# The first rest of a lookup tile on DVE, exponentials five chunks later, the steps behind them respaced

### What does this kernel compute?

```python
B, T, D = (2, 512, 192)
S, R, M, K = (8, 16, 64, 4)
H, G = (32, 64)

z = jnp.einsum('nd,sdr->nsr', xf, P)
scores = jnp.einsum('nsr,smr->nsm', z, C)
topv, topi = jax.lax.top_k(scores, K)
w = jax.nn.softmax(topv, axis=-1)
...
h = jax.nn.gelu(jnp.einsum('nsr,nskrh->nskh', z, W1g) + b1g)
yl = jnp.einsum('nskh,nskhr->nskr', h, W2g) + b2g
comb = jnp.einsum('nskr,nsk->nsr', yl, w)
comb = comb.reshape(xf.shape[0], S * R)
out = jax.nn.gelu(comb @ G1 + g1b) @ G2 + g2b
```

### What does the change do?

The exponentials of a tile go from chunk 72 to 77 and the masks from 72 to 76. The first rest goes from GpSimd's queue to DVE's. Normalize comes at chunk 79 instead of 76, the two rests at 81 and 83 instead of 78 and 80, the transposes at 87 and 90 instead of 83 and 86, the copies at 91 and 94 instead of 87 and 90, the store at 94 instead of 90. From one lookup tile to the next these steps now move 8 chunks instead of 9, and the scores, maxima and marks 17 chunks instead of 16.

```diff
-    SCORES, SCORES_COPY, MAX, MARK0, MARK1, DIFF, GAP = 3, 7, 6, 11, 16, 18, 16
-    EXP, MASK, MASK_GAP, GAP2 = 72, 72, 1, 9
-    NORM, R1, R2, TA, CA, TB, CB, STORE = 76, 78, 80, 83, 87, 86, 90, 90
+    SCORES, SCORES_COPY, MAX, MARK0, MARK1, DIFF, GAP = 3, 7, 6, 11, 16, 18, 17
+    EXP, MASK, MASK_GAP, GAP2 = 77, 76, 1, 8
+    NORM, R1, R2, TA, CA, TB, CB, STORE = 79, 81, 83, 87, 91, 90, 94, 94
...
                     if i is not None:
                         normalize(pool, i)
-                    i = due(t, m, R1, GAP2)
-                    if i is not None:
-                        first_rest(pool, i)
                     i = due(t, m, R2, GAP2)
                     if i is not None:
                         second_rest(pool, i)
...
                     i = due(t, m, MASK, MASK_GAP)
                     if i is not None:
                         mask(i)
+                    i = due(t, m, R1, GAP2)
+                    if i is not None:
+                        first_rest(dve, i)
```

### What does the profiler show before the change?

The page is one execution under the profiler, slowest core; times in us unless marked ns, Lnnn a source line. Parts: engine busy times, 40 slices in busy tenths (PEclk is TensorE's granted clock), DMA queues, the critical chain, the costliest instruction groups (busy, mean ns, idle before and its releaser), DMA issues. The chain is left out here.

```text
span 1641.5 us, 25633 instructions
## 1 busy us (share of the span) xinstructions
PE 1393.2 (85%) x9667; PEld 822.9 (50%) x9667; DVE 792.5 (48%) x1928; ACT 553.9 (34%) x928; POOL 519.6 (32%) x594
## 2 busy tenths in 40 slices
PE   1988899999898885999997669884979989798898
PEld 0642577777376774888886235432332233232232
DVE  3333345555447411222221465555857768577575
ACT  0222333432231010111111110024766767666665
POOL 3710000100200366322222131133464545645443
PEclk9985579999589887999999569856989999898999
DMA  9400000000230033553455125015435244252542
GB/s 220 91 1 1 1 2 3 2 2 2 52 112 9 3 93 87 121 126 97 99 124 124 33 58 63 0 52 138 97 72 144 63 136 111 71 145 62 147 98 61
DMA packets 86270, 119.98 MB, mean 73 GB/s; under 512 B 30368, under 2 KB 76304, under 8 KB 84256
## 3 DMA queue, kind: packets, MB, share of 16 engines
q1 hardware_dynamic: 75591, 106.47, 26.4%
q0 software_dynamic: 8192, 6.98, 2.6%
q10 hardware_dynamic: 2364, 4.89, 1.2%
HBM read 100.33 MB, written 17.97 MB: 72 GB/s over the span
## 5 line engine op out<-in xcount | busy, mean ns | idle before, releaser
L1940 DVE TENSOR_TENSOR space<-space,st_p_w 128x448 f32<-128x448 f32 (+1 forms) x480 | 281.3, 606 | 163.6 <-PE st_p_w L2052 119.2
L1826 ACT ACTIVATE space<-st_p_h 128x896 f32<-128x896 f32 (+1 forms) x320 | 275.0, 895 | 162.0 <-PE st_p_h L2039 118.1
L1754 POOL TENSOR_TENSOR space<-space 128x448 f32<-128x448 f32 (+1 forms) x160 | 177.3, 1109 | 249.8 <-PE st_p_c L2078 90.2
L2052 PE MATMUL st_p_w<-st_wts,sel 96*128 96x448 bf16 (+1 forms) x480 | 174.1, 363 | 19.8 <-DVE space L1940 14.0
L2039 PE MATMUL st_p_h<-st_zmov,w1mov 99*128 99x448 bf16 (+1 forms) x640 | 177.0, 359 | 11.8 <-ACT space L1826 9.2
L2078 PE MATMUL st_p_c<-space,st_w 128*32 128x448 f32 (+1 forms) x1280 | 160.3, 562 | 14.4 <-POOL space L1754 13.5
L2052 PEld LDWEIGHTS st_p_w<-st_wts,sel 96*128 96x128 bf16 x480 | 46.7, 97 | 203.5 <-DVE space L1940 157.0
L1182 POOL DMA_INDIRECT y<-ex_yo,index x48 | 72.3, 1507 | 178.0 <-DVE ex_yo L1222 144.0
L1200 ACT ACTIVATE ex_sg<-ex_p_g 128x272 f32<-128x272 f32 x96 | 38.2, 397 | 260.2 <-PE ex_p_u L1255 260.2
L1264 PE MATMUL ex_p_y<-space,ex_hid 128*91 128x192 f32 (+1 forms) x576 | 99.6, 332 | 27.6 <-DVE ex_yo L1222 19.4
L1217 DVE TENSOR_TENSOR ex_hid<-ex_sg,ex_p_u 128x272 f32<-128x272 f32 x96 | 42.0, 438 | 153.3 <-ACT ex_sg L1200 153.3
(11 more groups left out here) (313 smaller groups left out, 2220.5 us busy)
## 6 DMA issues: line engine op xcount, KB each, us to landing
space<-wf SPq DMA_DIRECT2D x128, 224.0 KB, 3.7
space<-in_we_gu SPq DMA_DIRECT2D x16, 1152.0 KB, 7.6
space<-in_we_d SPq DMA_DIRECT2D x16, 576.0 KB, 9.1
space<-wf SPq DMA_DIRECT2D x32, 192.0 KB, 3.3
wt<-st_wT SPq DMA_DIRECT2D x17, 288.0 KB, 2.8
st_wts<-wt SPq DMA_DIRECT2D x24, 168.0 KB, 3.1
w1mov<-w_parts SPq DMA_DIRECT2D x6, 512.0 KB
st_zmov<-z_parts SPq DMA_DIRECT2D x24, 112.0 KB, 4.2
```

Of the source, the lines that this page charges most:

```text
L1754: pool.tensor_tensor(hw[4 * at % 8][:, 0:width(t)], g[2 * at % 3][:, 0, 0:width(t)], wb[at % 4][:, 0:width(t)], ALU.mult).then_inc(s_hwp, 1)
L1826: act.activation(g[at % 3][:, :, 0:width(t)], p_h[at % 2][:, :, 0:width(t)], ACT.Gelu_apprx_tanh).then_inc(s_g, 1)
L1940: dve.tensor_tensor(hw[at % 8][:, 0:width(t)], g[at // 2 % 3][:, m % 2, 0:width(t)], p_w[(by_dve(quad, x) - 1) % 2][:, 0:width(t)], ALU.mu ...
L2052: pe.matmul(p_w[k % 2][:, 0:width(t)], sel[:, c % 8, :], wts[:, 2 * s + c // 8 - HB, 0:width(t)], start=True, stop=True).then_inc(s_pw, 1)
```

### What were the times without the change?

| what | value |
|---|---|
| time, median of 3 runs | 1639.35 us (1633.76 to 1639.79) |
| profiled execution: its time, its span | 1643.34 us, 1641.5 us |
| mean granted TensorE clock, share of full speed | 0.872 |
| stream, first product on GpSimd to last (L1754) | 1143.1 to 1627.1 us |
| busy in the span: PE, DVE, ACT, POOL | 85%, 48%, 34%, 32% |
| a quad where nothing waits (L1754 starts at 1282.11 and 1284.43) | 2.32 us |
| PE idle ahead of L2078, released by POOL L1754 | 13.5 us, 9 times |
| POOL idle ahead of L1754 from 1180 us to 1560 us, released by DMA of `wf` | 54.1 us, 14 times |
| PE idle ahead of the transposes into `st_p_l` (L2007) from 1100 us on, put down to "issue" | 9.4 us |

### What did the forecast say?

A loop of copy, store, spreading DMA and product was taken to pace the stretch at 8.2 us per lookup tile; a gain of 6 to 9 us against losses of 6 and 6 us gave +4 us, likeliest 1643 us, 1628 to 1658.

### Did it help?

Change in run time: +0.78%.

The changed kernel took 1649.67 us (median of 20 runs, 1644.67 to 1663.44), the kernel before 1638.07 us (20 runs, 1628.68 to 1655.53). The ratio is 1.0078, 95% interval 1.0061 to 1.0094: slower by 0.8%.

What follows compares the result with a forecast made beforehand.

Steps and rivals of the forecast that it cites:

- What bounds the stretch: Making the next tile's weights: a loop through copy, store, spreading DMA, product and gelu was to stay 8.2 us per lookup tile.
- The rest's move itself: First rest from GpSimd (18 us in all) to DVE (about as much added): work mostly off the path.
- The gain: Between second copies: TensorE's 1.66 us wait for the second rest goes, about 0.7 us per interval, some 6 to 9 us.
- The loss: Stores in the middle of a quad cost 6 us; a later start with less gap costs another 6 us.
- The later start and the closer spacing: Start four chunks later with less gap packs the same loops into fewer chunks: 1 to 2 us per tile, 6 us.
- The strongest way to slower: DVE's rest beside GpSimd's products stretches, holding back DVE's products by 1.5 us for each of 14 lookup tiles: 1660 us.

### Why was the prediction right in kind and too small?

The forecast was 1643 us, 4 us above the time then known, within 1628 to 1658, with "within 0.5%" as the likeliest outcome (0.40) and "slower by over 0.5%" at 0.32. Measured were 1649.67 us and a ratio of 1.0078 (1.0061 to 1.0094): inside the range and on the side of the forecast, but about three times the size.

The main cause of the outcome is the new offsets, not the rest's move to DVE. With the rest back on GpSimd and the offsets kept the kernel was still 1.0% slower (1.0063 to 1.0138); with the rest alone moved to DVE it was the same (1.0006, 0.9978 to 1.0035). Of the offsets made alone in the kernel before, 8 chunks instead of 9 from one lookup tile to the next cost 0.70% (1.0043 to 1.0097) and a start four chunks later 0.41% (1.0016 to 1.0066); 17 chunks instead of 16 between the scores cost nothing (0.9985, 0.9961 to 1.0009).

- What bounds the stretch: right. The prediction said that a store waits in SyncE's queue for its copy and holds up the spreading DMA behind it, so that from the second copy of one lookup tile to that of the next it takes about 8.2 us, with the new offsets too. In the changed kernel it took 7.5 to 8.2 us. With the stores issued from ScalarE's queue it took 5.7 to 7.4 us, and the kernel before became 0.8% faster, the changed one 0.4% faster than the kernel before. As the loop stays near 8 us, eight chunks to an interval instead of nine only mean that fewer products run inside it and more outside it.
- The rest's move itself: right in saying that it mostly lies off the path. The rest cost DVE 11.7 us in the stream, less than the 18 us or so of the forecast, and moved alone it cost no time (ratio 1.0006).
- The gain, the step that failed: I counted 6 to 9 us because TensorE would no longer wait for the second rest. That wait went, 12.3 us of waits at the transposes became 0.2 us, but the wait for GpSimd's product at the next quad sum grew from 13.5 to 25.5 us. The length of the loop was set elsewhere, and with one wait gone the next one grew. From first to last copy the four tiles became 2 us shorter in all, and moving the rest alone gave nothing that can be measured.
- The loss: I counted 6 us for stores in the middle of a quad and 6 us for the later start with closer spacing. That the 12 us agree with the 11.6 us measured between the medians is luck, since the split was wrong: the third intervals between second copies grew by 0.8 and 1.2 us, and only two of the four tiles have one, so 2 us; the second intervals, which end with a store of the same kind, shrank by 0.6 to 1.3 us.
- The later start and the closer spacing, undersized: I took them together as 1 to 2 us per tile, 6 us. Made alone in the kernel before, the start cost 6.8 us and the spacing 12.2 us between the medians. In the trace of the changed kernel the first copy comes 1.9 us later per tile, and the time from it to the tile's end shrinks by only 1 us in four tiles, although four chunks fewer are left in each. In the tiles with four lookup tiles the stretch behind the last copy took 12 to 13 us with the last copy at chunk 117 or 118, and 12 to 12.6 us at 121 with the start alone moved: the queue there waits for the last store to land, then issues the next tile's weights, then the last spread.
- The strongest way to slower, the rest stretched on DVE by GpSimd's products to 1.5 us and 1660 us: did not happen. Its larger half took 0.55 us each of 14 times. The 0.89 us that the forecast went by was a mean of three in the kernel before, ahead of the stream: twice 0.55 us and once 1.56 us (at 1121.14 us), while GpSimd was running. In the changed kernel's stream none of the 14 falls on a GpSimd instruction. The Trainium skill, "SBUF — State Buffer", section "SBUF: two separate sides", says that a DVE operation with two SBUF inputs and a GpSimd operation that reads SBUF shut each other out; the 1.56 us fits that. So does the kernel with the rest alone moved, where the smaller half began on a product of GpSimd's four times and took 1.06 to 1.20 us instead of 0.28; even there the kernel was not slower.

Not settled: how the two parts share the loss inside the changed kernel. Alone they add up to 1.1%, which fits the 1.0% of all offsets with the rest on GpSimd; that the whole change lost only 0.8% may be the rest's move, but the intervals overlap. The changed kernel with its start put back ended at 1.0049 (1.0021 to 1.0078), which leaves the start 0.3% and the rest of the offsets 0.5%, each about as large as its uncertainty. The changed kernel with a spacing of nine ended at 1.0108 (1.0060 to 1.0155), above what the later start alone cost, and the reason is not shown. The granted clock goes along with it: its runs had a median of 0.864, the kernel before beside them 0.873. In the kernel before itself, runs at 0.878 and 0.867 took 1629.38 and 1647.98 us. With the spacing of eight alone the clock was lower as well (0.865 against 0.871), with the later start alone it was not (0.871), so on this evidence the start's loss does not come by the clock. How much of the other losses does was not tried. The stores taken out of the queue left half of the loss or more standing; what then makes the time from first to last copy equal at either spacing was not tried either.

### What carries over to other kernels?

When engines wait for each other in a loop through a DMA queue, find the loop's length first and count steps per loop. Here moving work between engines inside it, or spacing its steps closer, hardly changed the loop and left the displaced work to run outside it. A wait that disappears from the profile is a gain only if the interval around it got shorter. In a queue that is issued in order, as SyncE's was here, put an instruction that waits for late data where nothing urgent stands behind it, or into another queue: with the stores in ScalarE's queue the kernel before took 1625.14 us instead of 1640.84.

### What did the runs show of the hardware that was not expected?

In the loop TensorE's granted clock is not steady. Windows of 8 us in the third tile of the changed kernel (window, its length, busy us with counts for PE, PEld, DVE, ACT, POOL, then the granted clock, the DMA share and GB/s):

```profile
1415.00:1423.00 8.00, 6.32 (x50) 2.60 (x47) 5.20 (x10) 4.96 (x7) 3.41 (x5) 1.00 0.46 106
1423.00:1431.00 8.00, 7.17 (x45) 2.93 (x45) 4.26 (x8) 5.00 (x7) 4.58 (x8) 0.79 0.46 102
1431.00:1439.00 8.00, 5.93 (x45) 2.35 (x45) 3.59 (x6) 4.90 (x7) 3.43 (x6) 1.00 0.43 102
```

A mean of 0.79 is a mixture of the two levels, 1.2 and 2.4 GHz. Behind the wait of 1.92 us the quad sum took 1.72 us; at the next wait, of 0.76 us, it took 0.96 us. The interval from copy to copy that lies in the slow window came out at 7.93 us, the one ahead of it, at full clock, at 8.14 us. So within this loop the lower clock did not lengthen the interval; that it costs nothing elsewhere is not shown.
